# One weight split less beside the last attention tile of a batch, and the next batch's first x group loaded and normed during that attention

**Profiler page.** How to read it: one execution, slowest core, us unless ns; L and a number is a source line. 1 busy time by engine, 2 the same in 40 slices (tenths; PEclk the granted TensorE clock), 3 DMA queues, 4 the chain that set the end, 5 groups by cost and what they waited for, 6 DMA issues and landing times. The chain is left out here.

```text
span 4794.3 us, 68000 instructions
## 1 busy us (share of the span) xinstructions
PE 4093.5 (85%) x24660; PEld 3387.6 (71%) x24660; DVE 3474.5 (72%) x4975; ACT 2582.0 (54%) x4869; POOL 2586.9 (54%) x1858
## 2 busy tenths in 40 slices
PE   8899999979899999978888866767888888888864
PEld 7788888858788888857777755656676666667653
DVE  5466666655566666627888889988888788888887
ACT  6544444437344444447677653256666666666665
POOL 3122222233122210026666656878899889998987
PEclk9999999989999999989999967889999999999996
DMA  2022222221122210024444431255655556556658
GB/s 85 30 88 72 87 81 78 88 86 40 51 88 72 87 58 20 22 70 144 153 135 140 137 107 63 77 174 165 182 179 176 177 176 186 177 170 184 193 163 316
DMA packets 271490, 572.90 MB, mean 119 GB/s; under 512 B 37169, under 2 KB 157746, under 8 KB 271154
## 3 DMA queue, kind: packets, MB, share of 16 engines
q1 hardware_dynamic: 246578, 534.98, 33.4%
q0 software_dynamic: 24576, 33.57, 3.9%
HBM read 445.64 MB, written 122.81 MB: 119 GB/s over the span
## 5 line engine op out<-in xcount | busy, mean ns | idle before, releaser
L1536 POOL TENSOR_TENSOR scan_drive_sb<-scan_b_wide_sb,scan_du_sb 128x1024 f32<-128x1024 f32 x512 | 1301.1, 2562 | 317.5 <-DVE scan_h_sb L1448 310.6
L1448 DVE TENSOR_TENSOR_SCAN scan_h_sb<-decay_bank,scan_state_sb,scan_drive_sb 128x512 f32<-128x512 f32 x896 | 1116.7, 1268 | 99.7 <-ACT decay_bank L1786 96.2
L1786 ACT ACTIVATE decay_bank<-scan_delta_sb,a_neg_sb 128x512 f32<-128x512 f32 x1024 | 700.7, 687 | 375.0 <-DVE scan_h_sb L1448 370.5
L958 PE MATMUL ybank<-v_low_hi_lo_sb,pt_hi_b_sb 128*128 128x384 f32 x2048 | 663.5, 358 | 22.0 <-DVE pt_lo_b_sb L838 14.4
L1455 DVE TENSOR_TENSOR scan_ch_sb<-c_pair,scan_h_sb 128x1024 f32<-128x1024 f32 x512 | 614.3, 1200 | 69.6 <-PE c_pair L1623 68.1
L1634 PE MATMUL y_bank<-identity_sb,scan_ch_sb 128*128 128x128 f32 x4096 | 655.0, 293 | 5.0 <-ACT scan_temp_sb L1804 4.9
L838 DVE TENSOR_TENSOR pt_lo_b_sb<-pt,pt_hi_b_sb 128x512 fp32r<-128x512 f32 x512 | 353.0, 690 | 413.7 <-ACT pt_hi_b_sb L1001 413.7
L1634 PEld LDWEIGHTS y_bank<-identity_sb,scan_ch_sb 128*128 128x128 f32 x4096 | 549.9, 153 | 111.4 <-issue 15.2
L1623 PE MATMUL c_pair<-scan_cc_sb,select_state_sb 128*128 128x512 f32 x1024 | 386.2, 461 | 258.9 <-DVE scan_ch_sb L1455 257.9
L992 ACT ACTIVATE p_b_sb<-scores,softmax_cols_b_sb 128x1024 f32<-128x1024 f32 x256 | 285.8, 1116 | 552.0 <-DVE softmax_cols_b_sb L832 413.3
L959 PE MATMUL ybank<-v_low_hi_lo_sb,pt_lo_b_sb 128*128 128x256 f32 x2048 | 572.3, 279 | 0.0
(11 more groups left out here) (325 smaller groups left out, 9912.0 us busy)
## 6 DMA issues: line engine op xcount, KB each, us to landing
scan_b_wide_sb<-b_scratch SPq DMA_DIRECT2D x512, 512.0 KB
w_hi_scratch<-split_hi_sb SPq DMA_DIRECT2D x51, 512.0 KB, 2.8
w_lo_scratch<-split_lo_sb SPq DMA_DIRECT2D x51, 512.0 KB, 4.1
expert_hi_sb<-w_hi_scratch SPq DMA_DIRECT2D x48, 512.0 KB
expert_lo_sb<-w_lo_scratch SPq DMA_DIRECT2D x48, 512.0 KB
x_b_sb<-x SPq DMA_DIRECT2D x16, 512.0 KB, 4.0
g_scratch<-g_out_b_sb SPq DMA_DIRECT2D x16, 512.0 KB, 3.0
split_raw_sb<-WgT SPq DMA_DIRECT2D x16, 512.0 KB, 5.5
```

The costliest lines, as they stand in the source:

```text
L958: e.matmul(k.y_bank[:, 0:D + P], k.pt_hi[n % 2][:, cols], kv.v[:, block, :], start=(kb == 0), stop=False, skip_group_check=True)
L1448: e.tensor_tensor_scan(k.h[i % H_BUFFERS][:, j, :], k.decay_banks[S % DECAY_BANKS][:, :], k.drive[i % DRIVE_BUFFERS][:, j, :], start, ALU. ...
L1536: e.tensor_tensor(k.drive[i % DRIVE_BUFFERS][:, :, :], k.b_wide[i % B_BUFFERS][:, :, :], k.du[c % 2][:, :].unsqueeze(1).broadcast_to([P, P ...
L1786: e.activation(k.decay_banks[S % DECAY_BANKS][:, :], k.delta[c % 2][:, :], ACT.Exp, scale=wt.a[:, n:n + 1]).then_inc(k.s_decay, 1)
```

**Starting point.**

- measured, median of 3 runs: 4803.73 us (4799.2 to 4808.76)
- the profiled execution's own time: 4796.07 us
- its span in the trace: 4794.3 us
- busy over the span: PE / DVE / ACT / POOL: 85% / 72% / 54% / 54%
- 960 to 1020 us, late in the attention of batch 0: PE / DVE / POOL busy: 57.05 / 37.65 / 14.09 us, granted clock 1.00
- 1027 to 1051 us, from that attention's end to the FFN's start: PE / DVE / POOL busy: 0.54 / 4.49 / 7.80 us, granted clock 0.50
- load of an x group (512 KB), from issue to landing, median: 4.0 us
- store of a low weight half (512 KB), from issue to landing, median: 4.1 us

**Computes.**

```python
xn = layernorm(x)
q, k, v = split(mix_precision_matmul(xn, weight_qkv))      # two bands of the columns in fp16, one in fp32
s = softmax(q @ k.T / sqrt(256)) @ v @ out_w.T + out_b     # per batch, 4096 x 4096
g = silu(gelu(xn @ bw1.T + b1) @ bw2.T + b2)               # bw: binarized weights, 256 -> 1024 -> 256
x = x + s * g
```

**Change tried.** The weight split moves away from the last tile of a batch: `weight_beside` gives none there and shifts all later ones by one tile, so the 51 blocks end beside tile 51 in place of tile 50, and the store of a split that stood behind the last tile of batch 0 is gone. The x group 8 (the first of batch 1) is loaded in the residual of tile 28, its statistics are taken in that of tile 29 and it is normed in that of tile 30. For this the FFN's three x buffers, two of its output buffers and its norm's small tiles are placed in SBUF behind the room that the attention uses. The FFN's order of work leaves out the same steps for group 8.

```diff
--- before.py
+++ after.py
@@ -265,6 +265,8 @@
         self.raw_wo = room.sb("wo_raw", [P, DC, D])
         self.low = room.sb("low_band", [P, 3 * DC, P], F16)
         self.raw_w1 = ffn.g_out[0:2]
+
+    def late_raw(self, ffn):
         flat = ffn.g_out[2][:, :, :].rearrange("p a b -> p (a b)")
         self.wk = flat[:, 0:DC * D].rearrange("p (c n) -> p c n", c=DC)
         self.wq_low = flat[:, 2 * D:3 * D].rearrange("p (c n) -> p c n", c=DC)
@@ -383,15 +385,13 @@
         super().__init__(nc, ctx, sems, "ffn")
         self.banks = [self.ps(f"ffn_bank{i}", [P, BANK]) for i in range(8)]
         self.turn_bank, self.hid_banks, self.out_banks = self.banks[0], self.banks[1:4], self.banks[4:8]
-        self.x = self.ring("x_b", X_BUFFERS, [P, GT, D])
         self.xt_hi = self.ring("xt_hi_b", 2, [P, GROUP], F32R)
         self.xt_lo = self.ring("xt_lo_b", 2, [P, GROUP], F32R)
         self.xt_16 = self.ring("xt_16_b", 2, [P, GROUP], F16)
         self.x_16 = self.sb("x_16_b", [P, GT, P], F16)
-        self.g_out = self.ring("g_out_b", G_BUFFERS, [P, GT, D])
+        self.g_out = self.ring("g_out_b", 2, [P, GT, D])
         self.h_hi = self.ring("h_hi_b", SLOTS, [P, GROUP], F32R)
         self.h_lo = self.ring("h_lo_b", SLOTS, [P, GROUP], F32R)
-        self.ln = LayerNorm(nc, ctx, sems, "ln0")
         self.s_x = self.sem_ring("x_landed", X_BUFFERS)
         self.s_g_saved = self.sem_ring("g_saved", G_BUFFERS)
         self.s_turned = self.sem("turned")
@@ -408,6 +408,14 @@
         self.s_bias = self.sem("bias")
         self.s_gate = self.sem("gate")
 
+    def late_room(self, nc, ctx, sems):
+
+        room = Stage(nc, ctx, sems, "ffn_late")
+        self.above = room.sb("below_x_b", [P, 192])
+        self.x = room.ring("x_b", X_BUFFERS, [P, GT, D])
+        self.g_out += room.ring("g_late_b", G_BUFFERS - 2, [P, GT, D])
+        self.ln = LayerNorm(nc, ctx, sems, "ln0")
+
     def out_bank(self, G, i):
         return self.out_banks[2 * (G % 2) + i]
 
@@ -431,14 +439,41 @@
             begin(n)
 
 
+
+NEXT_GROUP = GROUPS
+AHEAD_LOAD, AHEAD_STATS, AHEAD_APPLY = SEQ // P - 4, SEQ // P - 3, SEQ // P - 2
+
+
+def ffn0_load(e, w, k, x_dram, G):
+    w.wait_ge(k.s_turned, 2 * (G - X_BUFFERS + 1))
+    w.wait_ge(k.s_kv, KEEPS * (G - X_BUFFERS + 1))
+    e.dma_start(k.x[G % X_BUFFERS][:, :, :], x_dram[G * GROUP:(G + 1) * GROUP, :].rearrange("(j p) d -> p j d", p=P)).then_inc(k.s_x[G % X_BUFFERS], 16)
+
+
+def ffn0_statistics(e, w, k, G, half):
+    x = k.x[G % X_BUFFERS]
+    w.wait_ge(k.s_x[G % X_BUFFERS], 16 * (G // X_BUFFERS + 1))
+    w.wait_ge(k.ln.s_normed, GT * G)
+    for j in (2 * half, 2 * half + 1):
+        e.bn_stats(k.ln.stats[:, j, :], x[:, j, :]).then_inc(k.ln.s_stats, 1)
+        w.wait_ge(k.ln.s_stats, GT * G + j + 1)
+        e.bn_aggr(k.ln.moments[:, j, :], k.ln.stats[:, j, :]).then_inc(k.ln.s_moments, 1)
+
+
+def ffn0_apply(e, w, k, G, half):
+    x = k.x[G % X_BUFFERS]
+    w.wait_ge(k.ln.s_rstd, G + 1)
+    for j in (2 * half, 2 * half + 1):
+        e.tensor_scalar(x[:, j, :], x[:, j, :], k.ln.moments[:, j, 0:1], k.ln.rstd[:, 1, j:j + 1],
+                        ALU.subtract, ALU.mult).then_inc(k.ln.s_normed, 1)
+
+
 def ffn0_sync(e, w, k, wt, a, b, g_dram):
     x_dram = a["x"]
 
     def load(G, s):
-        if s == 0:
-            w.wait_ge(k.s_turned, 2 * (G - X_BUFFERS + 1))
-            w.wait_ge(k.s_kv, KEEPS * (G - X_BUFFERS + 1))
-            e.dma_start(k.x[G % X_BUFFERS][:, :, :], x_dram[G * GROUP:(G + 1) * GROUP, :].rearrange("(j p) d -> p j d", p=P)).then_inc(k.s_x[G % X_BUFFERS], 16)
+        if s == 0 and G != NEXT_GROUP:
+            ffn0_load(e, w, k, x_dram, G)
 
     def save(G):
         w.wait_ge(k.s_gate, G + 1)
@@ -460,28 +495,12 @@
 
 
 def ffn0_vector(e, w, k, wt, kv, b):
...
     def load(G, s):
         first, half = part(LN_STATS_AT, s), part(LN_APPLY_AT, s)
-        if first is not None:
-            statistics(G, first)
-        if half is not None:
-            apply(G, half)
+        if first is not None and G != NEXT_GROUP:
+            ffn0_statistics(e, w, k, G, first)
+        if half is not None and G != NEXT_GROUP:
+            ffn0_apply(e, w, k, G, half)
         if s == TURN0_AT + 2:
             w.wait_ge(k.s_xt_16, G + 1)
             w.wait_ge(k.s_xt_hi, 2 * G + 1)
@@ -532,7 +551,7 @@
         e.tensor_tensor(kv.v[:, blocks, 2 * P:3 * P], x[:, :, P:D], f32(high), ALU.subtract).then_inc(k.s_kv, 1)
 
     def load(G, s):
-        if s == LN_RSTD_AT:
+        if s == LN_RSTD_AT and G != NEXT_GROUP:
             norm_rstd_gpsimd(e, w, k.ln, consts, GT, G)
         if s == KEEP_AT:
             keep(G)
@@ -722,6 +741,12 @@
     return ap.rearrange("(c p) n -> p c n", p=P)
 
 
+def weight_beside(t):
+
+    r = t - t // TILES
+    return r if t % TILES < TILES - 1 and r < WEIGHTS else None
+
+
 def attention_order(b, scores, running_max, exponentials, turn, values, accumulate, queries, residual):
 
 
@@ -765,7 +790,7 @@
     return None
 
 
-def attention_sync(e, w, k, b, a, g_dram, x1_dram, xn_dram, w_dram):
+def attention_sync(e, w, k, ffn, b, a, g_dram, x1_dram, xn_dram, w_dram):
     x_dram = a["x"]
 
     def split_load(r):
@@ -779,10 +804,11 @@
         e.dma_start(w_dram[1][r], f32(k.w_lo[r % 2][:, :])).then_inc(k.s_w_saved[r % 2], 16)
 
     def residual(t):
-        if t % TILES and t <= WEIGHTS:
-            split_save(t - 1)
-        if t < WEIGHTS:
-            split_load(t)
+        before, beside = weight_beside(t - 1) if t else None, weight_beside(t)
+        if before is not None:
+            split_save(before)
+        if beside is not None:
+            split_load(beside)
         rows = slice(t * P, (t + 1) * P)
         x, s_x, n = k.x[t % 2], k.s_x[t % 2], t // 2
         w.wait_ge(s_x, 32 * n)
@@ -797,21 +823,21 @@
         yield
         w.wait_ge(k.ln.s_normed, t + 1)
         e.dma_start(xn_dram[rows, :], k.xn[:, :]).then_inc(k.s_xn, 16)
+        if t == AHEAD_LOAD:
+            ffn0_load(e, w, ffn, a["x"], NEXT_GROUP)
 
     attention_order(b, nothing, nothing, nothing, nothing, nothing, nothing, nothing, residual)
-    if (b + 1) * TILES <= WEIGHTS:
-        split_save((b + 1) * TILES - 1)
 
 
 def attention_landings(k, b):
     n = (b + 1) * TILES
-    saved = min(n, WEIGHTS)
+    saved = min(n - (b + 1), WEIGHTS)
     return [(k.s_x[0], 16 * n), (k.s_x[1], 16 * n), (k.s_g[0], 16 * n // 2),
             (k.s_g[1], 16 * n // 2), (k.s_xn, 16 * n)] + [
         (sem, 32 * len(range(i, saved, 2))) for i, sem in enumerate(k.s_w_saved)]
 
 
-def attention_vector(e, w, k, wt, b):
+def attention_vector(e, w, k, ffn, wt, b):
     def queries(G, band):
         w.wait_ge(k.s_q_hi, DC * G + band + 1)
         w.wait_ge(k.s_scored, 8 * GT * (G - 1))
@@ -877,11 +903,16 @@
         norm_statistics_vector(e, w, k.ln, [x[:, :]], t)
         w.wait_ge(k.s_xn, 16 * t)
         norm_apply_vector(e, w, k.ln, [x[:, :]], [k.xn[:, :]], t)
+        for half in range(2):
+            if t == AHEAD_STATS:
+                ffn0_statistics(e, w, ffn, NEXT_GROUP, half)
+            if t == AHEAD_APPLY:
+                ffn0_apply(e, w, ffn, NEXT_GROUP, half)
 
     attention_order(b, nothing, running_max, nothing, turn, nothing, accumulate, queries, residual)
 
 
-def attention_gpsimd(e, w, k, consts, b):
+def attention_gpsimd(e, w, k, ffn, consts, b):
     def split(r, half):
         raw, hi, lo = (t[r % 2][:, half * BANK:(half + 1) * BANK] for t in (k.w_raw, k.w_hi, k.w_lo))
         w.wait_ge(k.s_w_raw[r % 2], 16 * (r // 2 + 1))
@@ -893,8 +924,9 @@
     def residual(t):
         acc, x, n = k.acc[t % 2], k.x[t % 2], t // 2
         yield
-        for half in range(2 if t < WEIGHTS else 0):
-            split(t, half)
+        r = weight_beside(t)
+        for half in range(0 if r is None else 2):
+            split(r, half)
         yield
         w.wait_ge(k.s_biased, t + 1)
         w.wait_ge(k.s_g[t % 2], 16 * (n + 1))
@@ -904,6 +936,8 @@
         e.tensor_tensor(x[:, :], x[:, :], acc[:, :], ALU.add).then_inc(k.s_x1, 1)
         yield
         norm_rstd_gpsimd(e, w, k.ln, consts, 1, t)
+        if t == AHEAD_STATS:
+            norm_rstd_gpsimd(e, w, ffn.ln, consts, GT, NEXT_GROUP)
 
     attention_order(b, nothing, nothing, nothing, nothing, nothing, nothing, nothing, residual)
 
@@ -2780,6 +2814,8 @@
             with ExitStack() as half:
                 ffn = Ffn0(nc, half, ctx)
                 w0.raw_room(Stage(nc, half, ctx, "w0_raw"), ffn)
+                ffn.late_room(nc, half, ctx)
+                w0.late_raw(ffn)
             with ExitStack() as half:
                 attn = Attention(nc, half, ctx)
         with ExitStack() as stage:
...
```

More of the change, by code:

```diff
@@ L2818, in vector @@
                 fence.compute(e, w, 1 + 2 * b)
-                attention_vector(e, w, attn, w0, b)
+                attention_vector(e, w, attn, ffn, w0, b)
                 fence.compute(e, w, 2 + 2 * b)
@@ L2828, in gpsimd @@
                 fence.compute(e, w, 1 + 2 * b)
```

(4 more changed lines are left out.)

**Effect.** Run time stayed within half a per cent, down by 0.24%.

The kernel after took 4790.8 us (median of 20 runs, 4778.17 to 4804.89 us) against 4802.9 us before (20 runs, 4792.51 to 4812.23 us): ratio 0.9976, 95% interval 0.9969 to 0.9983. That is 12.1 us less. The profiled execution of after took 4791.38 us, its span is 4789.6 us. Single executions of one kernel lie up to 20 us (before) and 27 us (after) apart, so the two spans (4794.3 and 4789.6 us) are no measure of the change; the stretch around the fence is.

A forecast was written before the change was run, and what follows sets the result against it. It took a 24 us serial chain through POOL, DVE and the queue, with PE idle, as the limit: 4.5 to 5, 2 and about 8 us saved, near 15, less 1 to 2, net 13 us (0.27%): 4791 us, range 4783 to 4800.

The forecast's parts named there:

- The split ahead of the last gate: Last tile of batch 0: without the weight split the product waits only for g, at about 1028, not 1032.86; 4.5 to 5 us.
- The weight stores behind the last tile: Store of xn to fence: 4.6 us with two 512 KB stores behind it, about 2.5 for the small store alone; worth 2 us.
- The estimate of 2.5 us for the landing of the small store alone: At the fence: the store of xn, without the two 512 KB stores after it, should land in about 2.5 us.
- Load, statistics, root and norm of the first group: FFN start: transposes begin right at the fence, sparing 9.25 us from x load to transposes; about 8 us after about 1 back.
- The counter-term of about 1 us: FFN start: second group's x still loads behind the fence (4.0 us), its statistics precede first group's low keys on DVE; 1 us back.
- Work inserted beside the attention: Attention's last tiles: four statistics and four normings on DVE, about 4 us inserted, PE sometimes waiting; costs 1 to 2 us.
- PE's clock in the gap: Gap between attention and FFN: PE's clock, 0.50 there, should come back neither much sooner nor later.
- Everything behind: Outside the stretch the change only shifts work; layer 1 follows rigidly behind its fence.
- The forecast's way to a slower kernel: Inserted DVE work stalls PE about 4 us, layer 1 falls into a worse pattern: about 4815 us; slower by over 0.2%: 0.05.

**Why the prediction was right.**

The forecast was 4791 us, 0.27% less than before, from 15 us saved at the turn from batch 0's attention to batch 1's FFN and 1 to 2 us lost within the attention. Measured were 4790.8 us, 12.1 us or 0.24% less. The main cause is that a serial chain, during which the TensorE (PE) did nothing, became shorter: PE's idle time there fell from 24.22 to 6.44 us. Of these 17.8 us some 14 reach the kernel, since the last two tile intervals of the attention (from one tile's division to the next) grew by 2.7 us together and the FFN's first hidden product comes 1.1 us later behind its transposes.

Undoing the change part by part on one chip split the gain. With the weight split moved alone the kernel took 4794.14 us, with the x group made ready ahead alone 4795.27 us, against 4801.39 us before; with the buffers at their new addresses alone 4802.51 us, no difference that the runs can show. Each of these ratios is known to about 4 us either way, so the sizes of the steps are read from the traces. Below, the "biased tile" is the attention's last output tile with its bias added, the "product with g" is GpSimd's gate behind it, and the "fence" is the point that all engines and the DMA queue must reach before the FFN begins.

- **The split ahead of the last gate**, put at 4.5 to 5 us. The product with g started 9.80 us behind the last tile's division before the change and 4.88 us behind it with the split moved alone: 4.9 us, as forecast. The reason held: GpSimd waited for a weight that is used in layer 1 only (7.22 us idle, 2.3 of them behind the biased tile), and then split it for 3.9 us, from 1029.01 to 1032.86. Counted from the biased tile the step looks larger (6.16 us before, 0.79 us with the split moved, 0.32 us in the kernel after), but there the biased tile itself comes later, while the landing of g sets the time of the product: 3.46 us behind the issue of its load in both kernels without this split.
- **The weight stores behind the last tile**, put at 2 us. From the store of xn to the next load it took 4.64 us, and 2.03 us without them: 2.6 us. With those stores cut to 8 KB each it was 2.58 us, so the fence had indeed waited for their data. The estimate of 2.5 us for the landing of the small store alone was too high: it landed in 1.7 us, as it already did in the kernel before. The Trainium skill, page "DMA: Bandwidth & Descriptors", section "Anatomy of one DMA — SWDGE (gpsimd) path", fits a DMA issued by GpSimd with a fixed part of about 2.0 us, most of it spent until the write is confirmed. The stores here go through SyncE's queue, and 8 KB in 1.5 us and 128 KB in 1.7 us show a nearly constant part too, of a smaller size.
- **Load, statistics, root and norm of the first group**, put at about 8 us net. From the x load to the transposes it was 9.25 us, and now PE starts with the fence. The counter-term of about 1 us was right as well: group 9 is still loaded behind the fence (its statistics start 3.98 us after that load is issued), and DVE computes the low keys of group 8 behind them, so the first hidden product comes 6.92 us behind the transposes and not 5.80. Net 8.2 us.
- **Work inserted beside the attention**, put at 1 to 2 us. Net it was 1.2 to 1.5 us. The statistics with their aggregations hold DVE from 1001.66 to 1003.89, and PE waits 2.03 us for the low half behind them; that wait was not there before, and this tile interval grew by 1.3 to 1.5 us. The four normings delay the last division: the next interval grew by 1.0 to 1.2 us, but the product with g then follows its division sooner by as much, 3.71 us in place of 4.88 with the split moved and 8.71 in place of 9.81 with it kept, because g or the weight had yet to land. From tile 29's division to the last product with g it took 50.26 us with the split moved alone and 51.47 us with both parts; with the split kept it took 54.88 us in the kernel before, 55.17 us with the new addresses alone and 56.42 us with the group made ready ahead. The forecast's range held, but it named no reason why only a part of the 4 us of inserted work should count; that the norming would pass during g's landing was not foreseen, and so far the size is luck. DVE's busy time of 37.65 in 60 us, 63%, did not keep PE from waiting: an average says nothing of the point in the order at which PE needs the next piece.
- **PE's clock in the gap**, expected neither to help nor to hurt. From the first transposes to the first hidden product the granted clock was 0.50 in both kernels, after an idle time of 24.22 us in one and of 6.44 us in the other. The first four hidden products began 0.4 to 0.6 us apart at that lower level in both, and over the first 8 us from there the granted clocks were 0.77 and 0.74. The Trainium skill, page "TensorE: Matmul & The Clock Gate", section "What's actually happening", lists 1.2 GHz for an idle array and 2.4 GHz for a busy one. The trace agrees: the 0.50 of the gap is the lower level.
- **Everything behind**, expected to follow rigidly. From the first hidden product to the division of tile 32 it was 197.45 us before and 197.72 us after, and from there to tile 63 794.66 and 794.39 us. For layer 1 the traces don't show it: counted from the attention's last store it took 2738.7 us in the trace of before and 2745.1 us in that of after.

In the traces the terms are 4.9, 2.6 and 8.2 us saved and 1.5 us lost, in sum 14.2 us (78.28 against 64.05 us over the stretch), where the forecast had 13; the medians give 12.1 us, with an interval of 8.2 to 14.9 us. That forecast and median agree to 0.2 us is luck at this width. Layer 1 took 2738.7 us in the trace of before and 2740.5 us in that of before with the small last store; 2742.4 us with the new addresses alone and 2742.5 us with the split moved alone; 2745.1 us in the kernel after and 2745.9 us with the group made ready ahead alone. These are in the order of the parts, but each is one execution, and single executions of a kernel lie 12 to 27 us apart. The medians of the two parts, 7.3 and 6.1 us less than before, match their shorter stretches (7.2 and 6.1 us) and give no sign of such a loss, but at 4 us either way they can't exclude it. Whether some us are lost in layer 1 or are scatter stays open. The forecast's way to a slower kernel, a PE stalled for the full 4 us of inserted work and a layer 1 in a worse pattern that loses more than the gap gives, is not borne out: with the new addresses alone the ratio was 0.9998 (0.9990 to 1.0007), and with both parts the kernel is faster.

**What to carry to other kernels.**

At a fence between stages, list what the last piece of work does that the fence doesn't need, and what the next stage could begin with data that is there already: both lie on the serial path at full length, while the same work beside a busy stage cost 1.2 to 1.5 us and saved 9.3 us at the fence. A side job that is free beside another tile (beside tile 30 GpSimd had finished its split and stood idle for 6.67 us until the biased tile came) is not free beside the last, where nothing hides its wait for a DMA; and its store delays the fence as well. When work is inserted on an engine that the bottleneck engine waits for, its price is read from where it stands in the order and not from the engine's busy share: the statistics stood ahead of a piece that PE needed at once and lengthened that tile's interval by 1.3 to 1.5 us, while the norming stood ahead of a wait for a DMA and cost next to nothing. A step that ends with a wait for a DMA is better measured from a point ahead of the work than from the piece just before it: counted from the biased tile, which itself had come later, the moved split looked worth 5.4 to 5.8 us, and counted from the division it was worth 4.9.

**What the runs showed of the hardware that was not expected.**

A store on SyncE's queue took 1.5 us to land with 8 KB and 1.7 us with 128 KB, while of two 512 KB stores issued 0.5 us apart the first took 2.8 us and the second 3.8 (in the kernel before, 1020 to 1040 us). Between 8 and 128 KB the size of a store mattered little; what counts is whether it is there. In one trace, with the group made ready ahead alone, the last 128 KB store took 2.6 us and the two of 512 KB behind it 3.4 and 4.2 us; no run shows why. The DMA view of the kernel before:

```profile
w_hi_scratch<-split_hi_sb SPq DMA_DIRECT2D x2, 512.0 KB, 2.8
w_lo_scratch<-split_lo_sb SPq DMA_DIRECT2D x2, 512.0 KB, 3.8
...
xn_scratch<-xn_out_b_sb SPq DMA_DIRECT2D x2, 128.0 KB, 1.7
```
